# Quantization moved from ScalarE to VectorE, one step of the group loop reordered, and half of the key layer norm emitted later, in a fused linear-attention and ternary feed-forward kernel

**Trace summary.** One profiled execution on the slowest core, in us unless ns is written; L12 is line 12 of the kernel. 1 busy time (PEld: TensorE's weight loads), 2 busy tenths in 40 slices (PEclk: granted clock), 3 DMA queues, 4 the chain that ended last, 5 costly groups with the idle time before them and its releaser, 6 DMA issues.

```text
span 3813.1 us, 33783 instructions; the slowest of 8 cores (3783.7 to 3813.1 us)
## 1 busy us (share of the span) xinstructions
PE 2094.8 (55%) x10640; PEld 1032.3 (27%) x10640; DVE 1288.5 (34%) x2173; ACT 1105.5 (29%) x1513; POOL 142.4 (4%) x203
## 2 busy tenths in 40 slices
PE   0142567555556367465566367465565476456465
PEld 0132444221222234221222234222222243222122
DVE  0666443433231143433321243432321234432321
ACT  0121221234343122234343122234334112243433
POOL 0232100000000000000000000000000000000000
PEclk9998676677888676677888667687887667688787
DMA  9898711211111311211111311301111311301101
GB/s 197 237 213 228 114 26 31 63 59 31 28 31 36 119 28 29 84 39 31 28 31 36 119 32 25 104 18 31 28 31 42 116 31 26 105 18 27 37 22 47
DMA packets 333137, 245.50 MB, mean 64 GB/s; under 512 B 304272, under 2 KB 304288, under 8 KB 328864
## 3 DMA queue, kind: packets, MB, share of 16 engines
q0 software_dynamic: 97440, 184.58, 17.8%
q1 hardware_dynamic: 235520, 58.74, 8.1%
HBM read 159.41 MB, written 33.55 MB: 51 GB/s over the span
## 4 chain that ended last, share of the span: by engine, by line
PE 33%; DVE 20%; DMA 17%; ACT 17%; issue 8%; ACTq 2%; DVEq 2%; another core or an unknown queue 0%; SPq 0%; POOLq 0%; POOL 0%; PEldq 0%; PEld 0%
PE pb L976 12%; PE pb L896 9%; PE pb L495 5%; DMA af<-x 5%; DMA abf<-abf 4%; DMA af<-w 3%; ACT abf L942 3%; PE pb L502 3%; ACT af L938 3%; DMA w2q_t<-w2qs 3%; ACT af L905 2%; PE pb L899 1%; DMA w2qs<-abf 1%; ACTq L941 1%; DMA wqkv_t<-w_qkv 1%
## 5 line engine op out<-in xcount | busy, mean ns | idle before, releaser
L896 PE MATMUL pb<-w1q_t,abf 128*128 128x512 fp8e4 x2048 | 568.5, 427 | 678.6 <-DMA abf<-abf 334.7
L976 PE MATMUL pb<-w2q_t,abf 128*128 128x512 fp8e4 x2048 | 460.5, 384 | 84.3 <-ACT s2rowr L965 84.3
L896 PEld LDWEIGHTS pb<-w1q_t,abf 128*128 128x128 bf16 x2048 | 196.0, 105 | 971.7 <-issue 827.1
L909 DVE TENSOR_REDUCE khs<-af 128x1 f32<-128x1024 f32 x128 | 156.2, 1220 | 707.8 <-ACT af L905 606.2
L495 PE MATMUL pb<-abf,wqkv_t 128*128 128x128 bf16 x2048 | 194.1, 286 | 228.1 <-DMA abf<-abf 228.1
L976 PEld LDWEIGHTS pb<-w2q_t,abf 128*128 128x128 bf16 x2048 | 197.3, 99 | 329.9 <-issue 107.7
L495 PEld LDWEIGHTS pb<-abf,wqkv_t 128*128 128x128 bf16 x2048 | 189.5, 134 | 232.1 <-issue 232.1
L905 ACT ACTIVATE af<-pb,scal 128x512 f32<-128x512 f32 x256 | 159.3, 685 | 259.3 <-PE pb L899 258.9
L938 ACT ACTIVATE af<-af,mw,scal 128x1024 f32<-128x1024 f32 x128 | 158.3, 1237 | 37.4 <-DVEq L194 24.3
L1009 DVE RECIPROCAL scal<-scal 128x1 f32<-128x1 f32 x32 | 5.2, 164 | 473.0 <-ACT scal L1005 473.0
L989 ACT ACTIVATE af<-pb,scal 128x512 f32<-128x512 f32 x32 | 22.0, 687 | 490.7 <-PE pb L980 490.7
(11 more groups left out here) (163 smaller groups left out, 2764.5 us busy)
## 6 DMA issues: line engine op xcount, KB each, us to landing
af<-w POOLq DMA_DIRECT2D x16, 2048.0 KB, 9.9
wqkv_t<-qkvs POOLq DMA_DIRECT2D x3, 6144.0 KB, 23.0
af<-w POOLq DMA_DIRECT2D x32, 512.0 KB, 5.3
af<-w POOLq DMA_DIRECT2D x16, 1024.0 KB, 9.9
af<-x POOLq DMA_DIRECT2D x32, 512.0 KB, 3.9
w1q_t<-w1qs POOLq DMA_DIRECT2D x4, 4096.0 KB, 16.1
w2q_t<-w2qs POOLq DMA_DIRECT2D x4, 4096.0 KB, 25.9
out<-x POOLq DMA_DIRECT2D x32, 512.0 KB, 2.9
```

The source lines that it names most:

```text
L896: PE.matmul(Bk[bb0 + n2][:, :], lhsT=xf[:, kk, :], rhs=w1q[:, kk, hs0:hs0 + 512], start=(kk == 0), stop=False)
L909: vo(f"qp{slab}", [], lambda slab=slab: V.tensor_reduce(out=khs[:, r, 60 + slab:61 + slab], in_=g_sb[:, slab * 1024:(slab + 1) * 1024], ax ...
L976: mi = PE.matmul(Bk[4 + n2][:, :], lhsT=xq2_fm[:, kk, :], rhs=w2q[:, kk, n2 * 512:n2 * 512 + 512], start=(kk == 0), stop=False)
```

**Old kernel.**

| | before |
|---|---|
| median of 3 runs | 3823.1 us (3812.16 to 3877.55) |
| profiled execution | 3814.62 us |
| span of the slowest core in it | 3813.1 us |
| TensorE matmul busy | 2094.8 us, 55% |
| VectorE (DVE) busy | 1288.5 us, 34% |
| ScalarE (ACT) busy | 1105.5 us, 29% |
| GpSimd (POOL) busy | 142.4 us, 4% |
| chain that ended last, by engine | PE 33%, DVE 20%, DMA 17%, ACT 17%, issue 8% |
| granted TensorE clock, mean of each core | 0.762 to 0.767 of full speed |

**Reference program.**

```python
x = x + ln(linear_attn(ln(x), W_qkv, W_o))
x = x + ln(ffn(ln(x)))

def linear_attn(x):            # 16 heads of 64, causal, state S carried over the chunks
    q, k, v = split(x @ W_qkv); k = ln(k)          # ln over each head's 64 numbers
    y = S @ q + causal(q k^T) v;  S = S + v^T k
    return y @ W_o

def act_quant(x):              # per token
    scale = 127.0 / clip(max(abs(x), axis=-1), EPS, None)
    return clip(round(x * scale), -128.0, 127.0), scale

def ffn(x):                    # 1024 -> 4096 -> 1024, ternary weights
    h = layernorm(x, gamma, beta)
    h = gelu(qlinear(h, w1, b1))
    return qlinear(h, w2, b2)  # qlinear: act_quant(x) @ weight_quant(w) / (scales) + b
```

**Patch.** Four things are edited.

1. Both rounding passes of `f_front` and of `f_q2` are issued on VectorE as `tensor_scalar` (multiply and add, then subtract) in place of ScalarE activations; the waits follow the data. `nmw` goes.
2. In the feed-forward loop `f_q2(gg)` stands ahead of `f_front(gg + 2)` instead of behind it.
3. `a_kchain` normalizes only the first half of the keys (8 heads) and starts its transpose; the second half is in `a_kapp_half(gg + 1, 1)`, emitted after `a_ln2(gg)`.
4. Each slab of Gelu waits for VectorE's reading of that slab of `g_sb` of the group before.

```diff
-            for half_ in range(2):
-                ... kcen, kapp, tp_dma of both halves, inside a_kchain(gg)
+            a_kapp_half(gg, 0)
+        def a_kapp_half(gg, half_):
+            ... kcen, kapp, tp_dma of one half
@@ attention loop
             a_ln2(gg)
+            if gg + 1 < G:
+                a_kapp_half(gg + 1, 1)
             if gg + 2 < G:
                 a_load(gg + 2)
@@ f_front
-            A.activation(out=fw, in_=h4, func=AF.Identity,
-                         scale=scal[:, r, SL_S1:SL_S1 + 1], bias=mw[:])
-            A.drain()
-            ai = A.activation(out=xq1_tm[:, sl, :], in_=fw, func=AF.Identity,
-                              bias=nmw[:])
+            vo("y1", ["s1"], lambda: V.tensor_scalar(
+                out=fw, in0=h4, scalar1=scal[:, r, SL_S1:SL_S1 + 1],
+                scalar2=mw[:], op0=ALU.mult, op1=ALU.add))
             if gg >= 2:
+                V.wait_ge(s_tp, ms[f"tp_xq1_{seg}_{gg-2}"])
+            vo("xq1", ["y1"], lambda: V.tensor_scalar(
+                out=xq1_tm[:, sl, :], in0=fw, scalar1=mw[:], scalar2=None,
+                op0=ALU.subtract))
@@ f_f1
                 A.wait_ge(s_pe, ms[f"pe_f1_{seg}_{gg}_{slab}"])
+                if gg >= 1:
+                    A.wait_ge(s_dv, ms[f"dv_xq2c_{seg}_{gg-1}_{slab}"])
@@ f_q2
             for hh in range(4):
-                A.activation(out=y2, in_=g_sb[:, hh * 1024:(hh + 1) * 1024],
-                             func=AF.Identity,
-                             scale=scal[:, r, SL_S2:SL_S2 + 1], bias=mw[:])
-                A.drain()
-                ai = A.activation(out=xq2_tm[:, hh * 1024:(hh + 1) * 1024],
-                                  in_=y2, func=AF.Identity, bias=nmw[:])
-                A.drain()
+                vo(f"y2{hh}", ["s2"], lambda hh=hh: V.tensor_scalar(
+                    out=y2, in0=g_sb[:, hh * 1024:(hh + 1) * 1024],
+                    scalar1=scal[:, r, SL_S2:SL_S2 + 1], scalar2=mw[:],
+                    op0=ALU.mult, op1=ALU.add))
+                vo(f"xq2{hh}", [f"y2{hh}"], lambda hh=hh: V.tensor_scalar(
+                    out=xq2_tm[:, hh * 1024:(hh + 1) * 1024], in0=y2,
+                    scalar1=mw[:], scalar2=None, op0=ALU.subtract))
@@ feed-forward loop
             if gg + 1 < G:
                 f_front_tp(gg + 1)
+            f_q2(gg)
             if gg + 2 < G:
                 f_front(gg + 2)
-            f_q2(gg)
             if gg + 1 < G:
                 f_f1(gg + 1)
             f_f2(gg)
```

More of the change, by code:

```diff
@@ L66, in build @@
     mw = SB("mw", [128, 1])
-    nmw = SB("nmw", [128, 1])
     epsv = SB("epsv", [128, 1])
@@ L268, in build @@
         op0=ALU.mult, op1=ALU.add))
-    vo("nmw", ["mw"], lambda: V.tensor_scalar(
-        out=nmw[:], in0=mw[:], scalar1=-1.0, scalar2=None, op0=ALU.mult))
     vmemset("epsm", epsv[:], EPS)
@@ L569, in a_kchain @@
                 V.wait_ge(s_pe, ms[f"pe_upd_{seg}_{gg-1}"])
-            kf = kln_fm[:, gg % 2, :, :]
-            for half_ in range(2):
[L572 to L596, removed]
@@ L597, in a_kchain @@
-            ms[f"dv_kln_{seg}_{gg}"] = ms[f"dv_kln1_{seg}_{gg}"]
+            a_kapp_half(gg, 0)
+        def a_kapp_half(gg, half_):
+            r = gg % 4
+            kp2 = Bk[2][:].rearrange("p (h e) -> p h e", e=64)
+            kp3 = Bk[3][:].rearrange("p (h e) -> p h e", e=64)
+            kf = kln_fm[:, gg % 2, :, :]
+            bk_ = kp2 if half_ == 0 else kp3
+            mu0 = 32 + half_ * 8
+            r0 = 16 + half_ * 8
+            vo("kcen", ["kmu"], lambda bk_=bk_, mu0=mu0, half_=half_:
+               V.tensor_tensor(
+                out=k2sq[:, half_ * 512:half_ * 512 + 512].rearrange(
+                    "p (h e) -> p h e", e=64),
+                in0=bk_,
+                in1=khs[:, r, mu0:mu0 + 8].unsqueeze(-1).broadcast_to([128, 8, 64]),
+                op=ALU.subtract))
+            vo("kapp", ["kcen", "krstd"], lambda half_=half_, r0=r0:
+               V.tensor_tensor(
+                out=kln_tm[:, half_ * 512:half_ * 512 + 512].rearrange(
+                    "p (h e) -> p h e", e=64),
+                in0=k2sq[:, half_ * 512:half_ * 512 + 512].rearrange(
+                    "p (h e) -> p h e", e=64),
+                in1=khs[:, r, r0:r0 + 8].unsqueeze(-1).broadcast_to([128, 8, 64]),
+                op=ALU.mult))
+            dv_inc(); ms[f"dv_kln{half_}_{seg}_{gg}"] = cnt["dv"]
+            SY.wait_ge(s_dv, cnt["dv"])
+            if gg >= 2:
+                SY.wait_ge(s_pe, ms[f"pe_sc2_{seg}_{gg-2}"])
+            tp_dma(kf[:, half_ * 4:half_ * 4 + 4, :],
+                   kln_tm[:, half_ * 512:half_ * 512 + 512])
+            ms[f"tp_k{half_}_{seg}_{gg}"] = cnt["tp"]
+            if half_ == 1:
+                ms[f"dv_kln_{seg}_{gg}"] = ms[f"dv_kln1_{seg}_{gg}"]
@@ L748, in build @@
         a_kchain(0)
+        a_kapp_half(0, 1)
         for gg in range(G):
@@ L819, in f_front @@
                 out=scal[:, r, SL_QM1:SL_QM1 + 1], in_=scal[:, r, SL_T3:SL_T3 + 1]))
[L820 to L823, removed]
             vo("tg", ["r4"], lambda: V.tensor_scalar(
@@ L848, in f_front @@
                 scalar1=swc[:, 0:1], scalar2=None, op0=ALU.mult))
-            dv_inc(); ms[f"dv_fr1_{seg}_{gg}"] = cnt["dv"]
-            A.wait_ge(s_dv, ms[f"dv_fr1_{seg}_{gg}"])
+            vo("y1", ["s1"], lambda: V.tensor_scalar(
+                out=fw, in0=h4, scalar1=scal[:, r, SL_S1:SL_S1 + 1],
+                scalar2=mw[:], op0=ALU.mult, op1=ALU.add))
             if gg >= 2:
-                A.wait_ge(s_tp, ms[f"tp_xq1_{seg}_{gg-2}"])
-            A.activation(out=fw, in_=h4, func=AF.Identity,
-                         scale=scal[:, r, SL_S1:SL_S1 + 1], bias=mw[:])
-            A.drain()
-            ai = A.activation(out=xq1_tm[:, sl, :], in_=fw, func=AF.Identity,
-                              bias=nmw[:])
-            ac_mark(ai); ms[f"ac_xq1_{seg}_{gg}"] = cnt["ac"]
+                V.wait_ge(s_tp, ms[f"tp_xq1_{seg}_{gg-2}"])
+            vo("xq1", ["y1"], lambda: V.tensor_scalar(
+                out=xq1_tm[:, sl, :], in0=fw, scalar1=mw[:], scalar2=None,
+                op0=ALU.subtract))
+            dv_inc(); ms[f"dv_xq1_{seg}_{gg}"] = cnt["dv"]
         def f_front_tp(gg):
@@ L862, in f_front_tp @@
             sl = gg % 2
-            PE.wait_ge(s_dv, ms[f"dv_fr1_{seg}_{gg}"])
+            PE.wait_ge(s_dv, ms[f"dv_xq1_{seg}_{gg}"])
             if gg >= 2:
@@ L871, in f_front_tp @@
             ac_mark(ai); ms[f"ac_s1row_{seg}_{gg}"] = cnt["ac"]
-            SY.wait_ge(s_ac, ms[f"ac_xq1_{seg}_{gg}"])
+            SY.wait_ge(s_dv, ms[f"dv_xq1_{seg}_{gg}"])
             if gg >= 2:
@@ L933, in f_q2 @@
             dv_inc(); ms[f"dv_s2_{seg}_{gg}"] = cnt["dv"]
-            A.wait_ge(s_dv, ms[f"dv_s2_{seg}_{gg}"])
             for hh in range(4):
                 if gg >= 1:
-                    A.wait_ge(s_tp, ms[f"tp_xq2_{seg}_{gg-1}_{hh // 2}"])
-                A.activation(out=y2, in_=g_sb[:, hh * 1024:(hh + 1) * 1024],
-                             func=AF.Identity,
-                             scale=scal[:, r, SL_S2:SL_S2 + 1], bias=mw[:])
-                A.drain()
-                ai = A.activation(out=xq2_tm[:, hh * 1024:(hh + 1) * 1024],
-                                  in_=y2, func=AF.Identity, bias=nmw[:])
-                A.drain()
-                ac_mark(ai); ms[f"ac_xq2c_{seg}_{gg}_{hh}"] = cnt["ac"]
+                    V.wait_ge(s_tp, ms[f"tp_xq2_{seg}_{gg-1}_{hh // 2}"])
+                vo(f"y2{hh}", ["s2"], lambda hh=hh: V.tensor_scalar(
[5 more added lines that the diff above has]
+                    scalar1=mw[:], scalar2=None, op0=ALU.subtract))
+                dv_inc(); ms[f"dv_xq2c_{seg}_{gg}_{hh}"] = cnt["dv"]
                 if hh % 2 == 1:
                     half = hh // 2
-                    SY.wait_ge(s_ac, cnt["ac"])
+                    ms[f"dv_xq2b_{seg}_{gg}_{half}"] = cnt["dv"]
+                    SY.wait_ge(s_dv, cnt["dv"])
                     if gg >= 1 and half == 0:
```

**After the run.** The edit saved 5.7% of the run time.

The changed kernel takes 3604.5 us (median of 10 runs, 3593.97 to 3648.76) against 3821.1 us before (median of 10): ratio 0.9428, 95% interval 0.9413 to 0.9444. It is 5.7% faster. The ratio compares only executions in the fast state; left out are for one the three after the change above 3638 us, in which the cores of one die ran at a lower granted clock (0.75 to 0.76 against 0.77 to 0.78).

The account below looks back on a forecast made before the run. No engine was taken as full in feed-forward; one chain through a group's engines sets its time, 61.4 us mid-segment. Sum: 3823 - 257 - 12 + 82 = 3636 us; predicted 3635 us, range 3575 to 3695.

Parts of the forecast that it names:

- The two terms: Whole kernel: feed-forward phase to save 257 us and another 12 us; attention to lose 82 us.
- The term for the feed-forward groups: Feed-forward loop: Gelu's table load 15 us after the addition instead of 25.7; 10.7 us from 6 groups in 4 segments, 257 us.
- The term for the last groups and the start of a segment: Feed-forward phase, last groups and start of a segment: another 12 us saved.
- The term for attention: Attention: load of x waits behind the second half's transpose; about 3.4 us added to 24 groups, 82 us.
- The prediction's case for a slower kernel: Feed-forward: VectorE becomes the chain and eats the whole gain, leaving attention's loss, 3905 us; slower by over 2%: chance 0.02.

**Why the prediction was right.**

The forecast was 3635 us, between 3575 and 3695 us, faster; measured were 3604.5 us. The two terms were off by 16 us (feed-forward gave more) and 19 us (attention cost less), both in the direction of the faster kernel, and the first is made of misses that partly cancel, as the terms below show. That the sum came out within 1% is in part luck.

**The main cause.** The kernel became 217 us faster because Gelu's wait in the feed-forward loop became 10.3 us shorter in each group in the middle of a segment (its table load comes 15.4 us instead of 25.7 us behind the addition that ends the tail of an earlier group); that came from two edits of the feed-forward loop, the rounding on VectorE and the new order. Before the change two waits in a row held Gelu back: VectorE's small operations of `f_q2` stood behind its long front, and ScalarE's rounding for that front stood ahead of Gelu in ScalarE's list. As long as `f_q2`'s passes stay on ScalarE, both have to go: the new order alone took 3816.3 us against 3812.0 us of the kernel before, and the front's rounding on VectorE alone 3853.6 us against 3824.3 us, so neither gains. Both together, with `f_q2`'s four fifths of the passes still on ScalarE, took 3573.2 us against 3812.0 us. All rounding on VectorE and the new order, with the key norm left as it was, took 3529.9 us. So 239 of these 282 us came from the place of the waits in the two lists, and 43 us more when `f_q2`'s passes moved as well.

These shares hold for that order of the steps. With all rounding on VectorE and the old order, the kernel took 3623.8 us: 188 us came without the new order, since nothing of ScalarE's rounding was left ahead of Gelu and its table load came 18.0 us behind the addition; the order then added 94 us. The wait that was added for each slab of Gelu, on VectorE's reading of that slab, cost nothing in the new order: VectorE had read the last slab 6.5 us before the table load began (2670.6 and 2677.1).

**That VectorE is the faster engine for these passes is not the main part**, though it is faster: 812 and 753 ns against 1237 and 1147 ns for 1024 float32 columns. With `f_q2`'s passes moved and the front's rounding left on ScalarE, four fifths of the work moved, the kernel took 3771.3 us against 3824.3 us. The Trainium skill, "ScalarE: Activation LUTs", section "Rules for kernel authors", advises VectorE for plain additions and multiplications; the trace agrees on each pass, by a factor of 1.5. Which pass is worth moving the rule does not say; here it was above all the short one. The Trainium skill, "VectorE: DVE Perf Modes", section "Mode 2×_2P — use both read ports for one tensor", says that a float32 operation with one tensor operand can read it through both ports while one with two cannot; the trace agrees in direction, 812 ns for the multiply-add of 1024 columns against 1225 ns for the addition of two tensors of that size.

**The term for the feed-forward groups** was 10.7 us for each of 24 groups, 257 us, from `f_q2` right behind the addition with pairs of passes of 1.8 us, then the new front up to its second square root. Measured it is 10.3 us in the middle of a segment (group 3 to group 7: 246.6 us to 205.4 us), by the mechanism that was forecast. Two changes of TensorE's clock that the sum did not have, 1.6 us won and 1.7 us lost in each group (below), happened to cancel. The first groups gave more, 30.1 us for two periods instead of 21.4, 35 us in four segments, which no term had: in group 1 `f_q2` waits for no tail and runs on VectorE under the second matmul. Over all the loop gave 285 us, where 269 were forecast.

**The term for the last groups and the start of a segment**, 12 us, was wrong: from the last feed-forward group's first matmul to the next phase's it takes about 120 us before and after, and in the last group 33.6 us between the starts of the second matmuls became 33.3 us. In the traces the second matmul of the group ahead had become 1.7 us longer (below), which ate what the faster rounding gave (from the addition's end to the last second matmul 10.8 us instead of 12.6 us).

**The term for attention** was 3.4 us for each of 24 groups, 82 us, because the load of x has to wait for the transpose of the second half of the keys. The mechanism was right: with the key norm put back 62 us came back. The size was off. The transpose was taken from a row of a whole tile, 3.1 us; the half tile's takes 2.4 us. The load now starts 5.1 us behind the attention group's addition instead of 0.7 us, but 1.6 us of the difference are passes that VectorE had made ahead of the addition before, so 2.9 us are added on the chain; the periods grew by 2.6 us on average, 63 us in all.

**Why nothing went wrong for VectorE.** The prediction's case for a slower kernel was that VectorE, with all in series, would become the chain. It is busy 26.8 us of a 52 us group, and the part that it does after the front's second square root, about 8 us with the new rounding, runs while TensorE works. The first matmul now runs almost without a stop, 19.7 us from first to last instruction instead of 31.6 us, and the two paths that feed it nearly tie: Gelu lets the third of its four slabs (a quarter of its output) start 0.2 to 0.4 us after the second has ended, and in part of the groups the chain that ended last runs not through VectorE but through the output DMA (2.9 us) and the transpose behind it (3.0 us). For that transpose TensorE waits 13.3 us in each group, as before.

**What to carry to other kernels.**

When an engine waits, read both in-order lists that lead there: find every operation that stands ahead of it and waits for something else. If two such waits follow each other, taking out either can gain nothing: here the two edits measured 3816.3 us and 3853.6 us alone (against 3812.0 us and 3824.3 us) and 3573.2 us together. So an edit that measured nothing alone is not yet refuted. Move the pass that stands between a long wait and the critical operation, even if it is the smallest one: with one fifth of the passes moved this kernel had 239 of the 282 us. And where, as in this program, an ordinary DMA is made to wait for all transposes ahead of it in program order, putting a transpose later in the program delays the next load: leaving out that part of this change would have made it 62 us faster.

**What the runs showed of the hardware.**

The denser first matmul had a price that was not expected. Windows over the first three quarters of the second matmul (us, busy time of each engine with instructions, then the granted TensorE clock, DMA share, GB/s), first of the kernel before, then after, then of the kernel with only the front's rounding on VectorE and the new order:

```profile
2784.50:2795.20 10.70, 10.68 (x49) 4.71 (x49) 2.60 (x4) 0.00 (x0) 0.00 (x0) 1.00 0.01 2
```

```profile
2690.20:2702.50 12.30, 12.27 (x49) 5.12 (x49) 2.62 (x4) 0.00 (x0) 0.00 (x0) 0.86 0.00 0
```

```profile
2613.80:2624.40 10.60, 10.60 (x49) 4.69 (x49) 2.60 (x4) 0.00 (x0) 0.00 (x0) 1.00 0.01 2
```

The same 48 matmuls take 10.5 us at a granted clock of 1.00 (2.4 GHz) before, and 12.2 us at 0.86, a mean of the two levels, after: over its first 3.8 us (2690.20 to 2694.00) the granted clock is 0.55, over the rest 1.00. TensorE waits 1.5 to 1.6 us ahead of them in all three. What differs is what it did before: in the kernel before it had stopped for 10.6 us inside the first matmul; after the change it had worked 19.7 us with no wait over half a microsecond. In the kernel with only the front's rounding moved it had stopped there for 1.2 us (medians of the middle groups: 10.4 us before, under half a microsecond after, 1.0 us in that kernel, and 2.8 us with all rounding on VectorE in the old order, whose second matmul mostly takes 10.5 us as well). So the lower clock is seen only where the stop is all but gone; that this is the cause was not tested.

On the other side the restart after that stop is gone. From the timelines of before and after, the slab that follows Gelu:

```profile
2772.49 3.52 PE L896 MATMUL pb<-w1q_t,abf 128*128 128x512 fp8e4 x8 [10.57 <-ACT af L905]
```

```profile
2679.79 1.89 PE L897 MATMUL pb<-w1q_t,abf 128*128 128x512 fp8e4 x8 [0.19 <-ACT af L908]
```

Eight matmuls behind the stop took 3.52 us; without it they take 1.89 us. The 1.6 us won here and the 1.7 us lost in the second matmul cancel in each group, so against the kernel before the clock neither helped nor hurt the sum, and the period shrank by just what Gelu's wait did. Against the kernel with only the front's rounding moved it did hurt: there Gelu's table load comes about 1.2 us later (medians 15.4 to 15.7 us against 16.6 to 16.9 us behind the addition), the slab behind it also takes 1.89 us, and the second matmul stays at 10.5 us, so that its groups are half a microsecond shorter. In the middle of a segment the clock took back what `f_q2`'s passes on VectorE had won.

A switch of ScalarE's function table costs 1.28 us in every trace, and the next activation starts at once behind it (2677.08 + 1.28, then 2678.38). The Trainium skill, "ScalarE: Activation LUTs", section "What ACT_TABLE_LOAD costs", gives 1283 ns for the load and about 1380 ns for a drain on top; the load agrees, and the drain's time does not show here. The load was not hidden behind the activation's own wait: with the old order and all rounding on VectorE it started only when VectorE had read the buffer (2575.89, behind the passes from 2574.14), which was one of the two reasons why that run took longer than its forecast.
